# Statistics and shift one step sooner, q and v of batch 1 swapped, last step reordered, in an attention and layer norm kernel

**Profile.** The page is one execution under the profiler, slowest core; times in us unless marked ns, Lnnn a source line. Parts: engine busy times, 40 slices in busy tenths (PEclk is TensorE's granted clock), DMA queues, the critical chain, the costliest instruction groups (busy, mean ns, idle before and its releaser), DMA issues.

```text
span 176.1 us, 3262 instructions
## 1 busy us (share of the span) xinstructions
PE 142.4 (81%) x1225; PEld 93.2 (53%) x1225; DVE 123.0 (70%) x185; ACT 90.4 (51%) x122; POOL 87.5 (50%) x134
## 2 busy tenths in 40 slices
PE   7898949895989898889898989798978784448570
PEld 7576626552656566566655665566654542323340
DVE  6174475858666878778967895789578976922863
ACT  2328372748284728572857285738573633602300
POOL 5003207131622252697169817980789065966551
PEclk9999999999999999999999999999999999956755
DMA  4894000500050014002500150011001000010211
GB/s 144 264 256 146 0 0 0 179 4 0 10 172 0 4 44 139 0 0 69 175 0 0 63 179 4 0 60 60 4 0 61 4 0 2 0 60 0 63 60 61
DMA packets 10816, 10.05 MB, mean 57 GB/s; under 512 B 680, under 2 KB 10800, under 8 KB 10800
## 3 DMA queue, kind: packets, MB, share of 16 engines
q1 hardware_dynamic: 9440, 9.05, 16.5%
q10 hardware_dynamic: 1360, 0.79, 1.5%
HBM read 7.74 MB, written 2.10 MB: 56 GB/s over the span
## 4 chain that ended last, share of the span: by engine, by line
PE 52%; POOL 20%; ACT 11%; issue 10%; DVE 5%; ACTq 0%; DVEq 0%; POOLq 0%
PE m_ps L474 12%; POOL prob L382 7%; ACT prob L731 7%; PE m_ps L543 7%; PE s_ps L502 6%; PE s_ps L508 5%; PE m_ps L492 4%; PE m_ps L571 4%; POOL z L426 4%; POOL rstd L412 3%; PE m_ps L550 3%; PE s_ps L577 2%; ACT z L750 2%; PE m_ps L556 2%; DVE bias L817 2%
## 5 line engine op out<-in xcount | busy, mean ns | idle before, releaser
L811 DVE TENSOR_SCALAR_CACHE_REDUCE s_copy<-s_ps 128x3072 bf16<-128x3072 f32 x16 | 53.7, 3357 | 26.3 <-PE s_ps L502 26.3
L382 POOL TENSOR_SCALAR_AFFINE_SELECT prob<-prob 128x512 f32<-128x512 f32 (+1 forms) x47 | 35.5, 781 | 62.3 <-ACT prob L731 62.3
L731 ACT ACTIVATE prob<-s_ps,bias 128x2048 f32<-128x2048 f32 (+1 forms) x32 | 47.6, 1538 | 4.3 <-DVE bias L817 4.3
L502 PE MATMUL s_ps<-qz,kT_b 32*128 32x256 f32 (+1 forms) x192 | 31.0, 491 | 4.5 <-ACT prob L731 3.8
L822 DVE TENSOR_TENSOR all_nonzero<-s_copy,all_nonzero 128x3072 bf16<-128x3072 bf16 x16 | 29.4, 1838 | 0.0
L543 PE MATMUL m_ps<-prob,v 128*32 128x256 f32 x240 | 19.2, 390 | 4.9 <-ACT v L725 2.5
L508 PE MATMUL s_ps<-qz,kT_b 32*128 32x256 f32 x128 | 22.5, 426 | 0.2
L502 PEld LDWEIGHTS s_ps<-qz,kT_b 32*128 32x128 f32 x192 | 15.0, 183 | 14.1 <-issue 8.4
L426 POOL TENSOR_TENSOR z<-z,beta_b 128x256 f32<-128x256 f32 x14 | 17.7, 1287 | 0.5
L474 PE MATMUL m_ps<-cT_b,wk 128*128 128x256 f32 x64 | 15.6, 384 | 0.6 <-ACT v L725 0.6
L492 PE MATMUL m_ps<-wv,cT_b 128*128 128x256 f32 x64 | 15.9, 392 | 0.2 <-ACT qz L714 0.2
(11 more groups left out here) (85 smaller groups left out, 170.8 us busy)
## 6 DMA issues: line engine op xcount, KB each, us to landing
xT_b<-in_xT_dram SPq DMA_DIRECT2D x8, 256.0 KB, 3.2
cT_b<-in_cT_dram SPq DMA_DIRECT2D x8, 256.0 KB, 3.9
x_b<-in_x_dram SPq DMA_DIRECT2D x8, 256.0 KB, 2.8
out_dram<-z SPq DMA_DIRECT2D x7, 256.0 KB, 2.7
wq<-in_WqT_dram ACTq DMA_DIRECT2D x2, 128.0 KB, 4.2
wk<-in_WkT_dram ACTq DMA_DIRECT2D x2, 128.0 KB, 4.5
wv<-in_WvT_dram ACTq DMA_DIRECT2D x1, 256.0 KB, 4.5
wo<-in_WoT_dram SPq DMA_DIRECT2D x1, 256.0 KB, 4.3
```

Of the source, the lines that this page charges most:

```text
L382: pool.affine_select(out=diag, in_=diag, compare_op=ALU.is_ge, fill=0.0, base=0, pattern=[[0, n] for n in free] + [[1, P]], channel_multip ...
L502: return nc.tensor.matmul(s_ps[:, EARLY_BANK[strip], at:at + (heads.stop - heads.start) * S], kT_b[p][rows, j, 0:P], qz[p][rows, j, heads, ...
L731: nc.scalar.activation(prob[m % 2][:, part], s_ps[:, :, :].rearrange("p a n -> p (a n)")[:, part], ACT.Exp, bias=bias[m % 2][:, :], scale= ...
L811: nc.vector.tensor_scalar(s_copy[m % 2][:, :], s_ps[:, :, :].rearrange("p a n -> p (a n)"), SCALE, None, ALU.mult, ALU.max, accum_out=gmax ...
```

**Timings so far.**

| What | Value |
|---|---|
| Time, median of 3 executions | 181.78 us (179.16 to 181.99) |
| Time of the profiled execution | 177.86 us |
| Its span | 176.1 us |
| Its mean granted TensorE clock | 0.949 of full speed |
| TensorE (PE) busy | 142.4 us, 81% |
| VectorE (DVE) busy | 123.0 us, 70% |
| ScalarE (ACT) busy | 90.4 us, 51% |
| GpSimd (POOL) busy | 87.5 us, 50% |
| PE in the chain that ended last | 52% |
| POOL in it | 20% |
| ACT in it | 11% |

**Task.**

```python
B, S, E = q.shape                      # 8, 256, 256; k and v are ctx_1024
qh = (q @ Wq.T).reshape(B, S, H, dh).transpose(0, 2, 1, 3)
kh = (k @ Wk.T).reshape(B, S, H, dh).transpose(0, 2, 1, 3)
vh = (v @ Wv.T).reshape(B, S, H, dh).transpose(0, 2, 1, 3)
scores = jnp.einsum('bhqd,bhkd->bhqk', qh, kh) / math.sqrt(dh)
scores = jnp.where(mask_pad == 0, NEG, scores)
scores = jnp.tril(scores)
scores = jnp.where(scores == 0, NEG, scores)
attw = jax.nn.softmax(scores, axis=-1)
out = jnp.einsum('bhqk,bhkd->bhqd', attw, vh)
out = out.transpose(0, 2, 1, 3).reshape(B, S, E)
out = out @ Wo.T + bo
return layer_norm(out + res, gamma, beta)
```

**Modification.** In the loop, a batch's statistics (`bn_stats`) directly follow its residual at the end of an odd step, `aggregate` moves forward in the even step, and GpSimd's `scale_and_shift` moves from the odd step to the even step before it, ahead of that step's triangles. The row transposes still stand ahead of the q projection and of the output product; that block is only rewritten. For batch 1 the projection of q moves from step 0 to step 1, into the place that its v had, and its v follows behind the maximum of step 1. In the last step three small matmuls are added once its first exponential is done. Behind the loop, the normalisation of the batch before the last moves from ScalarE and GpSimd to VectorE, in place in y; the last copy of o_sb goes from VectorE to ScalarE; the count of nonzero scores is summed on ScalarE instead of reduced on VectorE; and the checks that lead to the flag stand behind the last beta. The matmuls and the activation that warm up read a tile of their own. Declarations of tiles and semaphores are left out here.

```diff
@@ -364,8 +365,9 @@
                     load(b + 2)
                 if has(b - 3):
                     store(b - 3)
-            for b in range(B - 3, B - 1):
-                store(b)
+            store(L - 2)
+            sp.wait_ge(s_beta6, T)
+            sp.dma_start(out[L - 1, :, :].rearrange("(t p) e -> p t e", p=P), y[(L - 1) % 2][:, :, :]).then_inc(s_out[(L - 1) % 2], 16)
             for i in range(T):
                 sp.wait_ge(s_last_z, i + 1)
                 sp.dma_start(out[L, i * P:(i + 1) * P, :], y[L % 2][:, i, :]).then_inc(s_last_out, 16)
...
@@ -446,8 +448,9 @@
                     add_bias(b - 1)
                 if m == M - 2:
                     add_bias(L)
+                if j == 0 and has(b - 3):
+                    scale_and_shift(b - 3)
                 if j == 1 and has(b - 3):
-                    scale_and_shift(b - 3)
                     times_gamma(b - 3)
                     plus_beta(b - 3)
                 if m == M - 1:
...
@@ -455,9 +458,11 @@
                 triangles(m)
             times_gamma(L - 2)
             plus_beta(L - 2)
-            scale_and_shift(L - 1)
-            times_gamma(L - 1)
-            plus_beta(L - 1)
+            p = (L - 1) % 2
+            pool.wait_ge(s_agg, L * T)
+            pool.tensor_scalar(var_e[p][:, :], agg[p][:, :, 1], EPS, None, ALU.add).then_inc(s_var, 2)
+            pool.wait_ge(s_var, 2 * L)
+            pool.tensor_tensor(rstd[p][:, :], var_e[p][:, :], nhalf[:, :], ALU.pow).then_inc(s_rstd, 1)
             for i in range(T):
                 pool.wait_ge(s_last_var, i + 1)
                 pool.tensor_tensor(rstd[L % 2][:, i:i + 1], var_e[L % 2][:, i:i + 1], nhalf[:, i:i + 1],
...
@@ -574,7 +579,7 @@
 
             def keep_warm(bank, times):
                 for _ in range(times):
-                    nc.tensor.matmul(bank[:, 0:P], attnT[:, 0, 0:P], attnT[:, 0, 0:P], start=True, stop=True)
+                    nc.tensor.matmul(bank[:, 0:P], warm[:, :], warm[:, :], start=True, stop=True)
 
             pe.wait_ge(s_warm, 1)
             keep_warm(s_ps[:, 0, :], 9)
...
@@ -599,8 +604,6 @@
                     spread_max(0)
                     pe.wait_ge(s_v, 1)
                     project_k(1, A)
-                    pe.wait_ge(s_bias, 1)
-                    project_q(1, Bk)
                     continue
 
                 if j == 0 and has(b - 2):
...
@@ -609,20 +612,23 @@
                     attn_to_columns(L - 1, Bk)
 
                 if j == 0 and b < L:
-                    after(pe, s_ob, m - 1)
+                    if m == 2:
+                        pe.wait_ge(s_v, 2)
+                    else:
+                        pe.wait_ge(s_ob, m - 1)
                     after(pe, s_yx, b - 2)
                     project_k(b + 1, A)
+                elif m == 1:
+                    pe.wait_ge(s_k, 1)
+                    project_q(1, A)
                 elif b < L:
-                    if m == 1:
-                        pe.wait_ge(s_k, 1)
-                    else:
-                        pe.wait_ge(s_q, 2 * (b + 1))
+                    pe.wait_ge(s_q, 2 * (b + 1))
                     project_v(b + 1, A)
 
                 pe.wait_ge(s_v, (m - 1) // 2 + 1)
                 pe.wait_ge(s_tri, 3 * m)
                 if m == 1:
-                    pe.wait_ge(s_q, 2)
+                    pe.wait_ge(s_bias, 1)
                 elif m == M - 1:
                     pe.wait_ge(s_aTc, L)
                 elif j == 0:
...
@@ -636,6 +642,8 @@
                     pe.wait_ge(s_yx, L - 2 + j)
                 elif j == 0:
                     pe.wait_ge(s_k, b + 1)
+                elif m == 1:
+                    pe.wait_ge(s_q, 2)
                 else:
                     pe.wait_ge(s_v, b + 2)
                 pv_early(2 * m - 1, O_ps[1])
...
@@ -644,22 +652,28 @@
                 spread_max(m)
 
                 pe.wait_ge(s_ob, m)
-                if has(b - 1) and m < M - 1:
+                if m == 1:
+                    project_v(1, A)
+                elif m == M - 2:
                     pe.wait_ge(s_bias, m + 1)
-                    o_to_rows(b - 1, j, Bk)
-
-                if m == M - 2:
+                    o_to_rows(L - 1, 0, Bk)
                     out_project(L - 2, A)
                     pe.wait_ge(s_attn, (L - 1) * T + 1)
                     o_to_rows(L - 1, 1, Bk)
                 elif m == M - 1:
                     out_project(L - 1, A)
-                elif j == 0:
-                    project_q(b + 1, A)
-                elif has(b - 2):
-                    if b == 2:
-                        pe.wait_ge(s_wo, 16)
-                    out_project(b - 2, A)
+                    pe.wait_ge(s_exp, 2 * M - 1)
+                    keep_warm(last_t[0], 3)
+                else:
+                    if has(b - 1):
+                        pe.wait_ge(s_bias, m + 1)
+                        o_to_rows(b - 1, j, Bk)
+                    if j == 0:
+                        project_q(b + 1, A)
+                    elif has(b - 2):
+                        if b == 2:
+                            pe.wait_ge(s_wo, 16)
+                        out_project(b - 2, A)
             pe.wait_ge(s_tri, 3 * M - 2)
             pv_early(N - 2, last_O[0])
             pe.wait_ge(s_tri, 3 * M - 1)
...
@@ -756,7 +770,7 @@
                                   src[:, e * P:(e + 1) * P].rearrange("(c p) e -> p c e", p=P)).then_inc(s, 16)
             act.dma_start(wv[:, :, :], WvT.rearrange("(c p) e -> p c e", p=P)).then_inc(s_wv, 16)
             act.wait_ge(s_warm, 1)
-            nc.scalar.activation(act_warm[:, :], attnT[:, 0, 0:1], ACT.Exp).then_inc(s_act_warm, 1)
+            nc.scalar.activation(act_warm[:, :], warm[:, 0:1], ACT.Exp).then_inc(s_act_warm, 1)
             act.wait_ge(s_odd, 1)
             take_q0(0, s_q0p)
             for m in range(M):
...
@@ -770,7 +784,6 @@
                     exp(0, 0)
                     exp(0, 1)
                     take_k(1, A)
-                    take_q(1, Bk)
                     continue
                 if j == 0 and has(b - 2):
                     take_attn(b - 2, Bk)
...
@@ -781,17 +794,24 @@
                 if b < L:
                     if j == 0:
                         take_k(b + 1, A)
+                    elif m == 1:
+                        take_q(1, A)
                     else:
                         take_v(b + 1, A)
                 take_o(2 * m - 2, O_ps[0], s_oa)
                 take_o(2 * m - 1, O_ps[1], s_ob)
                 exp(m, 0)
                 exp(m, 1)
+                if m == 1:
+                    take_v(1, A)
                 if j == 0 and b < L:
                     take_q(b + 1, A)
+            normalise(L - 2)
             take_o(N - 2, last_O[0], s_oa)
-            normalise(L - 2)
-            normalise(L - 1)
+            take_o(N - 1, last_O[1], s_last_o)
+            act.wait_ge(s_count, 1)
+            nc.scalar.activation(count_copy[:, :], count_ps, ACT.Identity, bias=0.0, scale=1.0,
+                                 accum_out=total[:, :]).then_inc(s_total, 1)
             for i in range(T):
                 act.wait_ge(s_last_aT, i + 1)
                 act.wait_ge(s_y, L * T)
...
@@ -873,7 +893,7 @@
             def cut_triangle(diag, rows):
                 nc.vector.tensor_tensor(diag, diag, rows, ALU.mult).then_inc(s_tri_dve, 1)
 
-            nc.vector.memset(attnT[:, 0, 0:P], 0.0).then_inc(s_warm, 1)
+            nc.vector.memset(warm[:, :], 0.0).then_inc(s_warm, 1)
             nc.vector.memset(den_ok[:, :, :], 1.0).then_inc(s_ones, 1)
             nc.vector.memset(ok[:, :], 1.0).then_inc(s_ones, 1)
             nc.vector.memset(all_nonzero[:, :], 1.0).then_inc(s_ones, 1)
...
@@ -888,28 +908,29 @@
                 b, j = m // 2, m % 2
                 score_max(m)
                 if j == 0 and has(b - 3):
-                    statistics(b - 3)
+                    aggregate(b - 3)
                 elif m == M - 1:
                     statistics(L - 2)
                 score_bias(m)
                 if m == M - 1:
                     aggregate(L - 2)
                 score_nonzero(m)
-                if has(b - 1) and m < M - 1:
-                    take_den(b - 1, j)
-                    divide(b - 1, j)
-                if j == 0 and has(b - 3):
-                    aggregate(b - 3)
                 if m == M - 2:
+                    take_den(L - 1, 0)
+                    divide(L - 1, 0)
                     add_residual(L - 2, A)
                     take_den(L - 1, 1)
                     divide(L - 1, 1)
                     check_den(L - 1)
-                elif j == 1 and m < M - 1:
+                elif m < M - 1:
                     if has(b - 1):
-                        check_den(b - 1)
-                    if has(b - 2):
+                        take_den(b - 1, j)
+                        divide(b - 1, j)
+                        if j == 1:
+                            check_den(b - 1)
```

(50 more changed lines are left out.)

**Predicted.** No single engine was taken to bound the kernel; TensorE, busy 142.4 of 176.1 us, waits at three places the change touches. Terms sum to -6.4 us, less about an eighth, giving 176.2 us, range 172.5 to 180.0.

**After the run.** Change in run time: -4.7%.

The kernel after takes 171.78 us (median of 4 executions, 171.29 to 172.20); the kernel before, run beside it, takes 180.73 us (4 executions, 179.16 to 181.99). The ratio is 0.953, with a 95% interval of 0.943 to 0.963: 8.95 us or 5% less by the medians.

The account below looks back on a forecast made before the run.

Parts of the forecast that it names:

- the sum: Over the whole kernel: -2.4 - 1.3 - 0.6 - 1.2 - 2.0 - 1.1 + 0.6 + 1.6 = -6.4 us.
- the eighth taken off: About an eighth of the -6.4 us gain removed, for new waits on VectorE.
- v is in time in steps 7, 9, 11 and 13: In these odd steps TensorE no longer waits 0.60 us for v: 4 x 0.60 = 2.4 us less.
- the exchange of q and v gives 1.3 us: At the start, batch 1's q projection (1.89 us) no longer precedes step 1's scores: 1.3 us gained.
- step 15 gains 0.6 us: Shift work of about 1.5 us precedes step 14's triangles, but step 15 no longer waits for it: 0.6 us gained.
- the last triangles come 1.2 us sooner: Gamma, beta and shift of batch 5 finish sooner ahead of the last triangles: 1.2 us gained.
- the three added matmuls, with the shorter wait, save 2 us through the clock: Behind the loop, added matmuls and earlier triangles shorten TensorE's 4.87 us idle time, followed by half clock: 2 us gained.
- ScalarE's normalisation leaves the path for 1.1 us: Behind the loop, ScalarE's 1.09 us normalisation no longer stands ahead of the last attnT copies: 1.1 us gained.
- two more operations ahead of the last beta cost 0.6 us: Behind the loop, two more operations come before the last beta: 0.6 us lost.
- the checks 1.6: Some seven checks, each near 0.14 us plus a hand-off, now follow the last beta: 1.6 us lost.
- the two other terms of the loop: Timely v in the odd steps 7 to 13, 2.4 us, and batch 1's exchange of q and v, 1.3 us.

**Why the prediction was wrong.**

The main cause of the 8.95 us, and its largest part, is that statistics and shift are formed a step sooner. With the exchange of q and v alone the kernel took 178.06 us, with the sooner shift added to it 173.74 us, 4.3 us less, each within 0.8 us from execution to execution (the two ran on different chips, with medians of 179.83 and 179.96 us for the kernel before beside them). The sooner shift done alone took 3.3 us off the median, though in that pair the differences of the clock leave the ratio open (0.979 to 1.012).

The firmest part of it is that v is no longer late: the stretch from step 7 to step 14 took 60.74 us in each of the four traces of a kernel with the sooner shift, and 63.01 to 63.06 us in each of the five without it, 2.3 us. The other part lies behind the maximum of step 15, and most of it is clock. Gamma, beta and the shift of batch 5 are done earlier, so the last triangles come 2 us sooner behind step 15's bias; 1.1 us of that is lost ahead of the bias; and in all four traces with the sooner shift TensorE's clock stood at 1.00 in the weighted sum that waits for these triangles (the late weighted sum, the first behind the loop), in the five without it near 0.50. From that maximum to the end the kernel took 29.7 us with the sooner shift alone, before 32.1. But this part varies without the shift too: with the exchange alone the clock fell as well, came back sooner, and the stretch took 30.5 us. And of the 4.1 us by which the profiled execution with both differs from that with the exchange alone, 1.3 lie between steps 2 and 7, where both lose the clock in step 3 and the one with both for less long.

The exchange of q and v gave 1.8 us of median when done alone, by keeping long executions away; against the two shortest executions of before it gave nothing. Both together, all of the loop's change, took 173.74 us against 179.96. The new order behind the loop, added to these, is worth another 2.2 us of the profiled span; alone it was worth 0.4 us of the profiled stretch, as the triangles then came late (179.17 us against 179.96). The parts do not add up exactly, since each moves the places at which the clock falls.

The step that failed is what the sum was subtracted from, and with it a term put at nothing. All its rows come from one execution of 177.86 us, and the sum was taken off the median of three, 181.78 us. That execution was a short one: 7 of 40 executions of the kernel before took under 178 us. Of the 4.4 us by which the forecast of 176.2 was too high, 3.9 are this difference, 0.8 the eighth taken off, and 0.3 go the other way, as the profiled execution of the kernel after, 171.44 us, was a little shorter than its median too. What the longer executions lose is clock, and no term stood for getting it back. The wait of TensorE in step 1, 2.48 us, lets the clock fall to 0.50 in some executions and not in that one; a second profile of before, at a span of 180.5 us, shows the fall at 26 us and step 15 starting 4.4 us later. Filling the waits of steps 1 and 3 with small matmuls, in an otherwise unchanged kernel, brought the median from 179.83 to 177.45 us and all four executions under 178. That is 2.4 us which the sum could have had and did not.

Point by point, over the two profiled executions:

- That v is in time in steps 7, 9, 11 and 13, counted as 2.4 us: right. Measured 2.29 us over steps 7 to 14.
- That the exchange of q and v gives 1.3 us: nearly right as an order of work (step 1's maximum 1.54 us sooner, step 2's 1.00). Its effect on the clock was left out. It closes the wait of step 1, but all four traces with it lose the clock behind the wait of 1.37 us in step 3 (1.46 us from step 2 to step 7 in the kernel after), where one of four without it and without filling does.
- That step 15 gains 0.6 us although the shift of batch 4 moves ahead of the triangles of step 14: wrong. Against the maximum of step 15 the triangles start 1.7 us later, behind the shift's four operations (141.87 to 143.47 us), TensorE waits 3.21 us for them instead of 1.52, the clock falls to 0.50 from 146 to 148 us, and the bias comes 1.12 us later behind the maximum. The sum was off by 1.7 us here.
- That the last triangles come 1.2 us sooner: 2.05 us. Beta now takes 1.41 us for its two operations instead of 3.25: it runs at 147.18 us, ahead of VectorE's record of zeros (149.33 us), beside which it stood before. This was not foreseen. The variance, scale and shift, which now start beside that record, take 3.5 us instead of 1.9.
- That the three added matmuls, with the shorter wait, save 2 us through the clock: the size was right (5.95 to 3.55 us from the late weighted sum to the row transposes), the cause half wrong. Without those three matmuls the kernel took 170.20 us, with the clock at 1.00 and the same 3.55 us; with them but with late triangles the clock fell to 0.50. The gain comes with the earlier triangles and not with the matmuls.
- That ScalarE's normalisation leaves the path for 1.1 us: right, 1.22 us from the row transposes to the output product. What the sum left out is that the product itself now runs at full clock, 1.16 us to the first addition instead of 2.21.
- That two more operations ahead of the last beta cost 0.6 us and the checks 1.6: right for the first (0.58 us). The flag comes 1.36 us later behind the last beta, but 1.01 us of it is hidden: before, the span ended 2.78 us after the flag, now 1.77. That the store of the last rows set the end before is the likely reason; no run took it apart.
- The eighth taken off for new waits on VectorE: none that counts was found. The maximum of step 8 waits for the scores 0.30 us, less than before (0.68), but still waits for them and not for VectorE.

That the sum of -6.4 us matches the difference of the two profiled executions, 6.4 us (6.6 us of span), is luck. It counted too little gain by 0.9 us at the last triangles and by 0.4, 1.2 and 1.3 us in the stretches behind them, and too much by 1.7 us in step 15, by 1.5 for the fall of the clock at 42.8 us, and by 0.4 in the two other terms of the loop.

**What to carry to other kernels.**

Before a sum from one trace is subtracted from a median, look whether that execution is a typical one: where executions spread over several us, a long wait of TensorE in the trace can be a clock loss in another execution, as those of 2.48 and 1.37 us were here. Filling these waits took the long executions away, though it brought nothing to the short ones. Small results that many later steps need (here 1.6 us of scale and shift on GpSimd) belong in the idle time ahead of the long operation that everyone waits for, except where that idle time is already used: ahead of the triangles of step 14 the same move cost 1.1 us.

**What was not expected of the hardware.**

- One kernel has several times, by where the granted clock falls to 0.50: for the kernel before 176.90 us at a mean clock of 0.972, 177.74 at 0.949, 182.50 at 0.923. This is a one-core program, and its instructions were the same each time. The Trainium skill, TensorE: Matmul & The Clock Gate, Part 1, says that "the default state is throttled, and activity releases the throttle", and calls the number of matmuls that run at the lower clock at the start of a kernel run-variable. The traces here show such a difference in the middle of a kernel: falls behind waits of 1.37 and 2.48 us in some executions and none behind the same waits in others.
- Activity just ahead of a wait does not by itself hold the clock: three small matmuls ahead of a 3.51 us wait left it to fall, and with none ahead a 2.61 us wait kept it at 1.00. The waits differ in length and in what ran before them; what decides was not settled.
- Tiny GpSimd operations can take many times as long beside VectorE's: the variance's addition of 128x2 elements took 1.64 us at 149.50 us, beside VectorE's record of zeros (two inputs in SBUF), and 0.22 us for the same operation at 141.87 us. The Trainium skill, GPSIMD Engine Reference, section 1, lists GpSimd's SBUF interfaces as shared with VectorE, with contention for "DVE instructions in a 2-port perf mode or with two SBUF inputs"; this trace agrees, with 1.64 against 0.22 us.
